# Scan stage of a convolution-and-scan kernel: delta*u copied to PSUM, B's rows spread by reads from HBM

**Profiler page.** How to read it: one execution, slowest core, us unless ns; L and a number is a source line. 1 busy time by engine, 2 the same in 40 slices (tenths; PEclk the granted TensorE clock), 3 DMA queues, 4 the chain that set the end, 5 groups by cost and what they waited for, 6 DMA issues and landing times. The chain is left out here.

```text
span 28522.7 us, 241429 instructions
## 1 busy us (share of the span) xinstructions
PE 21818.3 (76%) x73020; PEld 9880.2 (35%) x73020; DVE 18802.5 (66%) x12035; ACT 9746.8 (34%) x16393; POOL 20877.2 (73%) x15388
## 2 busy tenths in 40 slices
PE   2477777777777777768888888788887888888887
PEld 1243334433443333333333333333333333333333
DVE  1223322332223222229999999999999999999999
ACT  0001110111011100015555555555555555555555
POOL 0577767776777677767777777777777777777777
PEclk6788988898889888889999999999999999999999
DMA  1334433444344433332222222222222222222222
GB/s 58 93 116 128 139 118 116 124 139 122 117 120 139 123 111 111 111 98 75 76 76 76 77 75 77 75 77 76 76 77 75 76 75 77 74 78 75 77 75 72
DMA packets 1276968, 2674.85 MB, mean 94 GB/s; under 512 B 204656, under 2 KB 665472, under 8 KB 1275904
## 3 DMA queue, kind: packets, MB, share of 16 engines
q1 hardware_dynamic: 833536, 1454.23, 15.3%
q0 software_dynamic: 442368, 1208.55, 14.2%
HBM read 2452.00 MB, written 209.98 MB: 93 GB/s over the span
## 5 line engine op out<-in xcount | busy, mean ns | idle before, releaser
L1527 POOL TENSOR_TENSOR hc<-hc,cs 128x1024 f32<-128x1024 f32 x4096 | 9625.0, 2355 | 3586.5 <-DVE hc L1450 3560.8
L347 POOL DMA_INDIRECT got<-corners_scratch,icur x9216 | 8769.4, 952 | 3925.8 <-issue 3889.9
L1450 DVE TENSOR_TENSOR_SCAN hc<-decay,pB 128x1024 f32<-128x1024 f32 x4096 | 9359.4, 2285 | 132.6
L1224 PE MATMUL pY<-hc,ident 128*128 128x512 f32 x14336 | 7427.1, 664 | 0.0
L826 DVE TENSOR_TENSOR weighted<-got,pW 128x4608 f32<-128x4608 f32 x512 | 2534.9, 4951 | 5585.8 <-DMA got<-corners_scratch,icur 5412.3
L1359 ACT ACTIVATE decay<-delta,nega 128x508 f32<-128x508 f32 x8192 | 5112.3, 707 | 1538.9 <-POOL delta L1513 1514.3
L1437 DVE TENSOR_TENSOR pB<-pB,du 128x1024 f32<-128x1024 f32 x4096 | 5044.7, 1232 | 241.3 <-POOL du L1517 108.1
L457 PE MATMUL pT<-ident,weighted 128*128 128x128 f32 x18432 | 2709.6, 319 | 2546.6 <-DVE weighted L826 2546.3
L1224 PEld LDWEIGHTS pY<-hc,ident 128*128 128x128 f32 x14336 | 3111.4, 217 | 3591.1 <-issue 3379.6
L481 PE MATMUL pC<-st,wc 128*64 128x512 f32 x18432 | 4301.5, 609 | 0.0
L613 ACT ACTIVATE st<-pT 128x512 f32<-128x512 f32 x2292 | 933.0, 503 | 8336.6 <-PE pT L457 8336.6
(11 more groups left out here) (156 smaller groups left out, 12402.1 us busy)
## 6 DMA issues: line engine op xcount, KB each, us to landing
cs<-crows_scratch SPq DMA_DIRECT2D x2048, 512.0 KB, 3.6
got<-corners_scratch,icur POOLq DMA_INDIRECT x9216
xs<-x SPq DMA_DIRECT2D x128, 512.0 KB, 6.1
corners_scratch<-xn SPq DMA_DIRECT2D x128, 512.0 KB
corners_scratch<-xn SPq DMA_DIRECT2D x128, 508.0 KB
xc<-x SPq DMA_DIRECT2D x128, 256.0 KB
x_scratch<-yo SPq DMA_DIRECT2D x128, 256.0 KB, 2.5
xin<-x_scratch SPq DMA_DIRECT2D x128, 256.0 KB, 4.2
```

Source lines behind the costliest of these rows:

```text
L347: pool.indirect_dma_start(out=got[:, n % 2, gk, :], out_offset=None, in_=table, in_offset=bass.IndirectOffsetOnAxis(ap=icur[:, n * GK + gk ...
L1224: last = nc.tensor.matmul(pY[:, h, :], ident[:, :], hc[:, buf, h, n * TOK:(n + 1) * TOK], start=False, stop=(j == PAIRS - 1 and n == terms ...
L1450: nc.vector.tensor_tensor_scan(hc[:, buf, h, :], decay[:, j % DECAYS, h, :, :, :].rearrange("p n s w -> p (n s w)"), pB[:, 1 - held if h = ...
L1527: pool.tensor_tensor(hc[:, buf, h, :], hc[:, buf, h, :], cs[:, j % CS, :], ALU.mult).then_inc(s_mc if added else s_hc, 1)
```

**Starting point.**

- time, median of three runs (lowest to highest): 28529.65 us (28525.07 to 28530.63)
- profiled execution, its own time / its span: 28524.47 us / 28522.7 us
- busy in the span: TensorE, VectorE, ScalarE, GpSimd: 76%, 66%, 34%, 73%
- of the 14,700 us from 13,700 to 28,400 (scan stage): TensorE busy: 11899.24 us
- VectorE busy there: 14355.27 us
- ScalarE busy there: 7937.74 us
- GpSimd busy there: 11344.26 us
- mean granted TensorE clock there (share of full speed): 0.92
- DMA engines' mean busy share there, bytes moved: 0.23, 76 GB/s
- the 2048 spreads of C, 512 KB each, issue to landing (median): 3.6 us

**Task.**

```python
u = silu(conv1d(h @ in_w[:, :256]) + cb)     # res is the other half of h @ in_w
dt, Bm, Cm = split(u @ xw, [8, 24])          # 8, 16 and 16 columns
delta = softplus(dt @ dtw + dtb)
A = -exp(A_log)
deltaA = exp(delta[..., None] * A)           # per token, channel and state
deltaBu = (delta * u)[..., None] * Bm[:, :, None, :]
h_t = deltaA_t * h_(t-1) + deltaBu_t         # from zero, along the tokens
y_t = sum over the states of h_t * C_t
out = (y + u * Dp) * silu(res) @ out_w
```

**Change tried.** TensorE no longer spreads B, and the bf16 parts, their splitting on ScalarE and VectorE and the selector are gone. ScalarE copies the 40 projected rows once; 32 of them (B and C) go to HBM, and each pair of B's rows is read back to all partitions into one of four buffers, as C's pairs are. delta*u is copied by ScalarE to PSUM, after the third pair of decays of its step; VectorE's multiply reads B from SBUF and delta*u from PSUM, and writes one PSUM buffer, which the scan reads. GpSimd no longer adds the two states of the first two pairs; TensorE sums them all. In TensorE's slots the sum over states now comes first, both halves of the in-projection with the convolution lie in the third slot, and the delta projection in the sixth; the gate is in VectorE's third slot, and delta after GpSimd's sixth. The diff, cut to its core:

```diff
     STEPS = TURN * TURNS
     LAG = 3
     HCS = 6
+    BS = 4
     CS = 4
-    ADDED = (0,1)
     BC = 2 * N
-    DT0 = 3 * BC
-    XP = DT0 + R
+    XP = BC + R
...
+        du = sb("du", [P, HALVES, TOK])
+        proj = sb("proj", [XP, TOK])
...
+        bs = sb("bs", [P, BS, 2 * TOK])
...
-        pB = ctx.enter_context(nc.psum_tensor("pB", [P, 2, 2 * TOK], F32))
+        pX = ctx.enter_context(nc.psum_tensor("pX", [P, 2 * TOK], F32))
+        pD = ctx.enter_context(nc.psum_tensor("pD", [P, HALVES, TOK], F32))
...
-                    for copy in range(3):
-                        load(wx[:, l, h, copy * BC:(copy + 1) * BC], w_x[l, part, R:R + BC])
-                    load(wx[:, l, h, DT0:XP], w_x[l, part, 0:R])
+                    load(wx[:, l, h, 0:BC], w_x[l, part, R:R + BC])
+                    load(wx[:, l, h, BC:XP], w_x[l, part, 0:R])
...
-            def write_c(k, s):
-                wait_apart(s_crow, s + 1)
-                sp.dma_start(crows[k % 2], crow[N:2 * N, :]).then_inc(s_cw, 16)
-
-            def broadcast_c(k, s, j):
+            def write_rows(k, s):
+                wait_apart(s_rows, s + 1)
+                sp.dma_start(bcrows[k % 2], proj[0:BC, :]).then_inc(s_written, 16)
+
+            def across(k, row):
+                pair = bcrows[k % 2, row:row + 2, :].rearrange("(o n) t -> o (n t)", o=1)
+                return pair.to_broadcast([P, 2 * TOK])
+
+            def broadcast(k, s, j):
+                wait_apart(s_bmul, 2 * (PAIRS * s + j - BS + 1))
+                if j == 0:
+                    wait_apart(s_written, 16 * (s + 1))
+                sp.dma_start(bs[:, j % BS, :], across(k, 2 * j)).then_inc(s_bs[j % BS], 16)
                 wait_apart(s_hc, 2 * (PAIRS * s + j - CS + 1))
-                if j == 0:
-                    wait_apart(s_cw, 16 * (s + 1))
-                pair = crows[k % 2, 2 * j:2 * j + 2, :].rearrange("(o n) t -> o (n t)", o=1)
-                sp.dma_start(cs[:, j % CS, :], pair.to_broadcast([P, 2 * TOK])).then_inc(s_cs[j % CS], 16)
...
-                        broadcast_c(k, s, j)
+                        broadcast(k, s, j)
                         if j == 3:
                             move(k, t, first, last)
                         if j == 6 and not (last and k == TURN - 1):
-                            write_c((k + 1) % TURN, s + 1)
+                            write_rows((k + 1) % TURN, s + 1)
...
             def front_dt(k, s):
                 l = k // RING
                 pe.wait_ge(s_silu, 4 * s + 4)
-                pe.wait_ge(s_dts, s + 1)
-                nc.tensor.matmul(pM[:, 0, :], wdt[DT0:XP, l, 0:P], rest[DT0:XP, :],
-                                 start=True, stop=True).then_inc(s_dt, 1)
-                pe.wait_ge(s_rest, s + 1)
-                nc.tensor.matmul(pM[:, 1, :], wdt[DT0:XP, l, P:2 * P], rest[DT0:XP, :],
-                                 start=True, stop=True).then_inc(s_dt, 1)
+                pe.wait_ge(s_rows, s + 1)
+                for h in range(HALVES):
+                    nc.tensor.matmul(pM[:, h, :], wdt[BC:XP, l, h * P:(h + 1) * P], proj[BC:XP, :],
+                                     start=True, stop=True).then_inc(s_dt, 1)
...
-                terms = 1 if j in ADDED else 2
                 buf, _ = place(k, j, HCS)
                 for h in range(HALVES):
-                    for n in range(terms):
+                    for n in range(2):
                         last = nc.tensor.matmul(pY[:, h, :], ident[:, :], hc[:, buf, h, n * TOK:(n + 1) * TOK],
-                                                start=False, stop=(j == PAIRS - 1 and n == terms - 1))
+                                                start=False, stop=(j == PAIRS - 1 and n == 1))
                 last.then_inc(s_red, 1)
-
-            def broadcast(k, s, j):
-                g = k % 2
-                if j == 0:
-                    pe.wait_ge(s_low, s + 1)
-                ge(pe, s_scan, 2 * (PAIRS * s + j) - 1)
-                for n in range(2):
-                    last = nc.tensor.matmul(pB[:, j % 2, n * TOK:(n + 1) * TOK], pick[:, 2 * j + n, :],
-                                            bc[:, g, :], start=True, stop=True)
-                last.then_inc(s_bps, 1)
...
                 for j in range(PAIRS):
-                    broadcast(k, s, j)
-                    if j == 2 and has_front:
-                        front_u(kf, s + 1, t, 0, None if back is None else back + 1)
-                    if j == 3 and has_front:
-                        front_u(kf, s + 1, t, 1, None)
                     if j >= LAG:
                         reduce(k, s, j - LAG)
                     elif before:
                         reduce((k - 1) % TURN, s - 1, PAIRS - LAG + j)
+                    if j == 2 and has_front:
+                        front_u(kf, s + 1, t, 0, None if back is None else back + 1)
+                        front_u(kf, s + 1, t, 1, None)
                     if j == 0 and back is not None:
                         tail_back(s - 2, 2 * (s + 1), back)
                     if j == 0 and has_front and kf < RING:
@@ -1258,7 +1237,7 @@
                             front_res(kf, s + 1, 0)
                             front_res(kf, s + 1, 1)
                             front_xp(kf, s + 1)
-                        if j == 6:
+                        if j == 5:
                             front_dt(kf, s + 1)
...
-            def split_high(k, s):
-                g = k % 2
+            def copy_rows(k, s):
                 act.wait_ge(s_xp, s + 1)
                 ge(act, s_dt, 2 * s)
-                act.activation(rest[DT0:XP, :], pM[DT0:XP, 1, :], ACT.Copy).then_inc(s_dts, 1)
-                ge(act, s_cw, 16 * s)
-                act.activation(crow[:, :], pM[0:BC, 1, :], ACT.Copy).then_inc(s_crow, 1)
-                ge(act, s_bps, PAIRS * (s - 1))
-                act.activation(bc[:, g, :], pM[0:DT0, 1, :], ACT.Copy).then_inc(s_hi, 1)
-
-            def split_mid(k, s):
-                g = k % 2
-                act.wait_ge(s_rest, s + 1)
-                act.activation(bc[BC:2 * BC, g, :], rest[BC:2 * BC, :], ACT.Copy).then_inc(s_mid, 1)
-                ge(act, s_low, s)
-                act.activation(mid[2 * BC:DT0, :], rest[2 * BC:DT0, :], ACT.Copy).then_inc(s_mid, 1)
+                ge(act, s_written, 16 * s)
+                act.activation(proj[:, :], pM[0:XP, 1, :], ACT.Copy).then_inc(s_rows, 1)
+
+            def du_copy(k, s):
+                for h in range(HALVES):
+                    act.wait_ge(s_du, 2 * s + 1 + h)
+                    ge(act, s_bmul, 2 * PAIRS * s - 1 + h)
+                    act.activation(pD[:, h, :], du[:, h, :], ACT.Copy).then_inc(s_dup, 1)
...
@@ -1369,20 +1343,19 @@
                         softplus(kf, s + 1)
                     if j == 0 and before == 2:
                         out_copy((k - 2) % TURN, s - 2, output_of(k, i))
+                    if j == 2:
+                        du_copy(k, s)
                     if j == 5 and has_front:
-                        split_high(kf, s + 1)
+                        copy_rows(kf, s + 1)
                     if j == 4 and has_front:
                         silus(kf, s + 1)
                         act.preload_act_table_set("natural_log_exp_and_others")
                     if j == 1 and has_front and kf < RING:
                         normalise(kf, s + 1, t)
-                    if j == 5 and has_front:
-                        split_mid(kf, s + 1)
 
...
-            def split_rest(k, s):
-                g = k % 2
-                dve.wait_ge(s_hi, s + 1)
-                ge(dve, s_mid, 2 * s)
-                ge(dve, s_low, s)
-                nc.vector.tensor_tensor(rest[0:DT0, :], pM[0:DT0, 1, :], bc[:, g, :], ALU.subtract).then_inc(s_rest, 1)
-
-            def split_low(k, s):
-                g = k % 2
-                dve.wait_ge(s_mid, 2 * (s + 1))
-                nc.vector.tensor_tensor(bc[2 * BC:DT0, g, :], rest[2 * BC:DT0, :], mid[2 * BC:DT0, :],
-                                        ALU.subtract).then_inc(s_low, 1)
...
             def multiply_b(k, s, j, h):
-                g = k % 2
                 p = PAIRS * s + j
                 if h == 0:
-                    dve.wait_ge(s_bps, p + 1)
-                    if j == 0:
-                        dve.wait_ge(s_du, 2 * (s + 1))
+                    dve.wait_ge(s_bs[j % BS], 16 * (PAIRS // BS * s + j // BS + 1))
+                if j == 0:
+                    dve.wait_ge(s_dup, 2 * s + 1 + h)
                 ge(dve, s_scan, 2 * p + h)
-                held = j % 2
-                nc.vector.tensor_tensor(pB[:, 1 - held if h == 0 else held, :].rearrange("p (n t) -> p n t", n=2),
-                                        pB[:, held, :].rearrange("p (n t) -> p n t", n=2),
-                                        du[:, g, h, :].unsqueeze(1).to_broadcast([P, 2, TOK]),
+                nc.vector.tensor_tensor(pX[:, :].rearrange("p (n t) -> p n t", n=2),
```

(109 more changed lines are left out.)

**Outcome.** Change in run time: -1.7%.

The changed kernel takes 28,057.57 us (median of four runs, 28,050.73 to 28,059.24) against 28,529.39 us before (median of four, 28,525.07 to 28,530.63): a ratio of 0.9834 (95% interval 0.9822 to 0.9846), 472 us less. The forecast was 27,965 us in a range of 27,850 to 28,200; the direction and the range held, and 93 us of the expected gain did not come.

A forecast was written before the change was run, and what follows sets the result against it. VectorE was taken to bound the scan stage; 28,530 us less about 565 us for the two subtractions, with new and removed waits taken as equal, gave about 27,965 us, range 27,850 to 28,200.

The forecast's parts named there:

- this term: VectorE in the scan stage: the splitting's two subtractions leave, 2.35 us x 256 steps = 602 us, about 565 us showing after overlap.
- the multiply would keep its 1232 ns: VectorE's multiply: one operand still in PSUM and one in SBUF, so its duration of 1232 ns was taken as kept.
- the room for the doubled spreads: DMA in the scan stage: reading B doubles the 512 KB spreads, and a DMA share of 0.23 leaves room.
- TensorE's changed load: TensorE, each step: loses sixteen spreading matmuls and gains eight sums, counted as about even.
- delta, one slot earlier: ScalarE's copy of delta*u: delta comes about 9.4 us ahead, so the copy ends within half a microsecond of the need.
- I count 0.3 us of waiting a step: VectorE waiting for the copy of delta*u: 0.3 us a step, set against the 0.35 us wait that goes.
- The strongest opposite case of the forecast: ScalarE reaches the delta*u copy about 3 us late every step, 768 us lost: about 28,735 us; chance of slower 0.06.

**Why the prediction was right, and what it missed.**

The main cause of the gain is that VectorE, which bounds the scan stage, no longer does the two subtractions of the bf16 splitting. The forecast took 565 us for them, from their 1677 and 676 ns a step less some overlap. With the two, and the two ScalarE copies that feed them, left out of the kernel before and its order otherwise kept, the time fell from 28,528 to 27,964 us: 565 us, so this term was right in kind and size. That it came out to the microsecond is luck: the overlap was guessed, and the starts of the neighbouring instructions give 1.71 and 0.47 us a step, 558 us in 256 steps.

The larger subtraction was long for its work, 32 partitions x 512 elements in 1676 ns, because both its operands lay in SBUF while GpSimd read SBUF for its product by C. Three lines of the trace before:

```profile
12814.05 0.68 DVE L1425 TENSOR_TENSOR bc<-rest,mid 32x512 bf16<-32x512 f32 x1 [1.34 <-ACT mid L1322]
...
20038.06 2.35 POOL L1527 TENSOR_TENSOR hc<-hc,cs 128x1024 f32<-128x1024 f32 x1 [1.23 <-DVE hc L1450]
...
20039.28 1.67 DVE L1425 TENSOR_TENSOR bc<-rest,mid 32x512 bf16<-32x512 f32 x1
```

The first line is the same subtraction ahead of the first step, where GpSimd stood idle until 12821.02: 0.68 us. In the step shown it began inside GpSimd's product and ended at 20040.95, 0.54 us after that product. The first is the only one of the 256 under 1.60 us; the others took 1.60 to 1.69 us. With delta*u left in SBUF in the changed kernel, so that the large multiply too had both operands there, the same exclusion showed: either the multiply grew from 1.23 to 2.42 us and more or GpSimd's product from 2.35 to 3.39 us, and the kernel took 29,960 us. The Trainium skill (SBUF — State Buffer, Who interferes with whom) says that a VectorE instruction with two SBUF inputs and a GpSimd instruction that reads SBUF block each other for the whole instruction, the later one waiting; these traces agree, as the later one ended 0.54 us (the subtraction, 0.68 us alone) or 1.09 us (the multiply, 1.23 us alone) after the earlier.

That the multiply would keep its 1232 ns with B in SBUF and delta*u in PSUM was right (1228 ns). So was the room for the doubled spreads: the stage's DMA share rose from 0.23 to 0.44, and VectorE's list of waits has no entry for B. TensorE's changed load was called even: it was busy 6391 us of the 7,900 from 20,000 us before and 6470 after, and from 20,000 to 28,000 us VectorE's list of waits in the changed kernel does not name TensorE.

That delta, one slot earlier, would bring ScalarE's copy of delta*u to its need within half a microsecond was about right for ordinary steps: in one of them delta was ready 9.5 us ahead (9.4 forecast), the copy's first half ended about a third of a microsecond before the multiply, and the step fell from 60.95 to 58.46 us where both are ordinary. In part this fit is luck: the forecast's own terms, 2.65 us before and a slot of 7.2 us, add up to 9.85 us, and its list of what ScalarE does ahead of the copy lacks normalise, 0.76 us in four steps of eight. The margin is a third of a microsecond in steps with normalise, a whole one in the others, and that is all there is: with delta put back one slot, VectorE waited 6.4 to 7.4 us in every step and the kernel took 29,607 us.

The step that failed is "I count 0.3 us of waiting a step, as much as the 0.35 us wait for delta*u that goes". The 0.3 us has no working behind it, and the waiting does not lie evenly on the steps. The loop's body holds eight steps, a turn. Most steps wait for nothing; in the eighth of each turn VectorE waits 3.94 us, and at the start of the next turn 1.4 to 2.2 us. Over eight steps that is a mean of 0.72 us. The forecast asked whether ScalarE has time enough, not what ScalarE itself waits for ahead of the copy.

In that eighth step ScalarE normalises the first input of the next turn and waits for its norm (scale and shift), which VectorE copies only once it has ended its last scan of the step before; ScalarE works its list in order, so the copy of delta*u stands behind that wait, and VectorE in the end waits for its own late small copy, by way of ScalarE. The norm's copy stood there before the change too, but ScalarE then came to normalise 3.0 us after it; the earlier delta brings ScalarE there 3.8 us too soon. With the norm copied one step earlier and nothing else changed, VectorE's wait for the copy of delta*u went (64.3 us of 8,000 became 0.4), and the kernel took 27,944 us, 113 us less. The strongest opposite case of the forecast, normalise holding the copy, is thus what happened, but in one step of eight.

The rest closes. Step by step against the kernel before without its subtractions, the changed kernel loses 3.7 us in the eighth step (62.89 us against 59.17) and 0.9 us in the next, where the loop starts again (VectorE's wait there was 0.9 to 1.0 us and is 1.4 to 2.2), and wins 0.25 us in each of the other six (58.46 against 58.71), where the wait for delta*u is gone. That is 3.1 us a turn, as the mean turns say (475.3 against 472.2 us). 32 turns make 99 us; the stage's first gate, VectorE's product by silu(res) once a step, came 8.5 us earlier in the changed kernel (12,893.6 against 12,902.1), which leaves 90, and 94 us were measured (28,057.57 less 27,963.72). Why the loop's start costs VectorE 0.9 us more, 29 us in all, was not tried and stays open; it stayed when the norm was moved.

**What to carry to other kernels.**

When work is moved onto an engine with room and its result onto the critical path, its own length is the small question: list everything that stands ahead of it in that engine's order, and ask of each entry what it waits for, in every step of the loop's turn, since a wait that cost nothing before becomes the path's. On the engine that bounds a stage, price small instructions at their duration in the trace, not by their size: a subtraction over 32 partitions of 512 elements (1.68 us) cost more than a multiply over 128 partitions of 1024 (1.23 us) here. Where VectorE and GpSimd work side by side, one operand in PSUM can be worth a copy on a third engine: leaving that copy out cost 1,902 us here.

**What the runs showed of the hardware.**

The exclusion between VectorE and GpSimd goes by who starts first, by as little as 0.05 us, and which of the two that is changes from slot to slot: in the changed kernel with delta*u left in SBUF, VectorE kept its 1.23 us for slots on end while GpSimd's products took 3.39 us, until GpSimd had delta and delta*u to make as well; from there four of the next five multiplies took 2.15 to 3.41 us until the order turned back. The mean durations of the multiply and the product there (1688 and 3178 ns) hide this; only the timeline shows it.
